# Pair products of a recommendation tower: 24 features on each side, in-trio pairs on VectorE, one step of 18 gathers

**Trace summary.** How to read it: one execution, slowest core, us unless ns; L and a number is a source line. 1 busy time by engine, 2 the same in 40 slices (tenths; PEclk the granted TensorE clock), 3 DMA queues, 4 the chain that set the end, 5 groups by cost and what they waited for, 6 DMA issues and landing times.

```text
span 388.5 us, 8107 instructions
## 1 busy us (share of the span) xinstructions
PE 375.3 (97%) x3088; PEld 362.0 (93%) x3088; DVE 234.2 (60%) x720; ACT 158.6 (41%) x289; POOL 271.2 (70%) x289
## 2 busy tenths in 40 slices
PE   6799999899999999999999999999999999999987
PEld 6698999789999999999999999999999999999876
DVE  2599993996449754657446773757447763760120
ACT  2244534134443343344444334434443434435522
POOL 6777777777777777777777777777777777774020
PEclk9999999999999999999999999999999999999999
DMA  6987368553527245443526353453537254431220
GB/s 169 276 231 200 84 173 217 152 108 81 143 72 164 78 129 101 108 124 68 154 69 155 74 145 89 122 107 96 126 76 165 70 136 93 121 74 49 57 57 3
DMA packets 50234, 45.80 MB, mean 118 GB/s; under 512 B 30635, under 2 KB 42176, under 8 KB 50196
## 3 DMA queue, kind: packets, MB, share of 16 engines
q0 software_dynamic: 9024, 18.48, 19.7%
q1 hardware_dynamic: 28630, 16.12, 15.7%
q10 hardware_dynamic: 12542, 10.69, 11.9%
HBM read 39.27 MB, written 5.98 MB: 116 GB/s over the span
## 4 chain that ended last, share of the span: by engine, by line
PE 84%; DMA 8%; DVE 4%; SPq 1%; issue 1%; ACT 1%; DVEq 0%
PE shared L683 31%; PE prods L771 24%; PE shared L695 10%; PE shared L717 7%; PE turned L755 7%; DVE onehot L617 3%; DMA pids<-in_pick_ids 2%; PE shared L679 2%; DMA features<-in_tbl 2%; PE prods L695 2%; DMA hid<-in_w_pairs 1%; DMA products<-in_tbl 1%; DMA scratch<-products 1%; PE shared L744 1%; SPq L324 1%
## 5 line engine op out<-in xcount | busy, mean ns | idle before, releaser
L350 POOL DMA_INDIRECT rows<-in_tbl,gids x278 | 267.9, 963 | 85.8 <-issue 81.7
L617 DVE TENSOR_SCALAR onehot<-pids,row_id 125x256 fp32r<-125x256 int32 x568 | 177.4, 386 | 89.9 <-PE shared L683 78.4
L683 PE MATMUL shared<-onehot,halves 125*128 125x256 f32 x1120 | 148.5, 287 | 2.8 <-DVE onehot L617 2.8
L683 PEld LDWEIGHTS shared<-onehot,halves 125*128 125x128 f32 x1120 | 138.5, 191 | 5.3 <-ACT features L462 3.2
L771 PEld LDWEIGHTS prods<-features 128*108 128x108 f32 x1024 | 100.1, 175 | 2.4 <-issue 1.0
L771 PE MATMUL prods<-features 128*108 128x108 f32 x1024 | 101.0, 258 | 1.0 <-issue 0.5
L495 ACT COPY products<-prods 108x864 f32<-108x864 f32 x64 | 56.3, 880 | 51.2 <-PE prods L771 51.2
L462 ACT COPY features<-shared 128x256 f32<-128x256 f32 x77 | 28.7, 373 | 110.9 <-PE shared L683 96.0
L695 PE MATMUL shared<-x_half,w_half 128*128 128x256 f32 (+1 forms) x336 | 45.9, 286 | 0.0
L695 PEld LDWEIGHTS shared<-x_half,w_half 128*128 128x128 f32 (+1 forms) x336 | 42.1, 191 | 0.0
L484 ACT COPY features<-turned 128x512 f32<-128x512 f32 (+2 forms) x80 | 39.4, 532 | 3.5 <-issue 2.0
(11 more groups left out here) (44 smaller groups left out, 126.5 us busy)
## 6 DMA issues: line engine op xcount, KB each, us to landing
pids<-in_pick_ids ACTq DMA_DIRECT2D x71, 128.0 KB
scratch<-products SPq DMA_DIRECT2D x62, 91.1 KB
rows<-in_tbl,gids POOLq DMA_INDIRECT x278
x<-scratch SPq DMA_DIRECT2D x46, 52.0 KB
products<-in_tbl SPq DMA_DIRECT2D x5, 448.0 KB
features<-in_tbl SPq DMA_DIRECT2D x3, 448.0 KB
x<-in_bottom_t SPq DMA_DIRECT2D x8, 128.0 KB, 3.5
x<-scratch SPq DMA_DIRECT2D x46, 6.5 KB
```

What stands on the lines that cost most here:

```text
L350: pool.indirect_dma_start(rows[:, q % ROW_SLOTS, j * DIM:(j + 1) * DIM], None, tables[f][:, :], bass.IndirectOffsetOnAxis(ap=gids[:, s, t ...
L617: nc.vector.tensor_scalar(onehot[0:PICK_PART, w % ONEHOT_RING, :], ids[0:PICK_PART, :], row_id[0:PICK_PART, c:c + 1], None, ALU.is_equal). ...
L683: last = nc.tensor.matmul(dst, halves[0:PICK_PART, n, c, half, :], onehot[0:PICK_PART, (g * PICK_CHUNKS + c) % ONEHOT_RING, :], start=(hal ...
```

**Old kernel.**

| what | before |
|---|---|
| time, median of 3 runs | 389.74 us (389.26 to 391.26) |
| the profiled execution's own time | 390.32 us |
| span of the profile | 388.5 us |
| TensorE matmul busy | 375.3 us, 97% |
| VectorE busy | 234.2 us, 60% |
| ScalarE busy | 158.6 us, 41% |
| GpSimd busy | 271.2 us, 70% |
| GpSimd, 278 gathers (L350) | 267.9 us busy, 85.8 us idle before them, 81.7 of it "issue"; the last starts at 354.1 us |
| TensorE busy in the first 50 us, in the next 50 us | 44.04 us, 46.54 us |
| TensorE busy in every 50 us from 100 to 350 us | 50.00 us |
| VectorE busy in the first 50 us | 37.97 us |
| chain that ended last | PE 84%, DMA 8%, DVE 4% |

**Computes.**

```python
# 27 embedding tables of 1000 to 125000 rows x 128 floats; ids (2048, 27); all fp32
e = stack([tbl_f[ids[:, f]] for f in range(27)], axis=1)           # (2048, 27, 128)
inter = einsum('bfd,bgd->bfg', e, e).reshape(2048, 27 * 27)
x = inter[:, TRIL_IDX]                                             # 351 pairs i > j
z = concatenate([bottom, x], axis=1)
h = concatenate([z, bottom], axis=1)                               # 128 + 351 + 128 = 607
h = maximum(h @ W_top1 + b_top1, 0)                                # 512
h = maximum(h @ W_top2 + b_top2, 0)                                # 256
y = h @ W_top3                                                     # (2048, 1)
```

**Patch.** Three of the gathered features (slots 0 to 2) are left off the left operand of each pair product, and three others (slots 24 to 26) off the right operand, so it is 96 x 96 and not 108 x 108. The six pairs inside these two trios are then missing: VectorE multiplies the gathered rows, with the samples on the partitions, and adds them up; the six dots of a tile go through a DRAM scratch of their own, transposed by the DMA, into layer 1's third pair chunk. The products of a tile are written to the scratch by eight DMAs (before: four) and read by eight, and one more for the dots (before: six). Steps with an 18th gather in place of a pick: step 4 alone (before: steps 3, 4, 5).

```diff
-GATHERED_TOO = range(3, 6)
+GATHERED_TOO = range(4, 5)
 GATHERED = [f for f in range(FEATURES) if f not in PICKED] + PICKED[:1]
-SLOTS = GATHERED + PICKED[1:]
+TURN_WIDTH = 4
+SLOTS = GATHERED[:TURN_WIDTH] + GATHERED[2 * TURN_WIDTH:] + PICKED[1:] + GATHERED[TURN_WIDTH:2 * TURN_WIDTH]
+OUTER = 3
+INNER = FEATURES - OUTER
+OUTER_FIRST = [0, TURN_WIDTH - OUTER]
+OUTER_PAIRS = [(0, 1), (1, 2), (0, 2)]
...
-PROD_ROWS = FEATURES * QUADS
+PROD_ROWS = INNER * QUADS
...
-PAIR_READS = [[(0, c + 1, LONG, LONG_STRIDE),
-               (LONG, (7, 7 + CUT * CUT_STRIDE, 14)[c], CUT, CUT_STRIDE)] for c in range(CHUNKS)]
+PAIR_READS = [[(TOP + r, LONG, LONG_STRIDE) for r in (1, 2, 3)],
+              [(TOP + 4, LONG, LONG_STRIDE), (SIDE, INNER * OUTER, 1)],
+              [(TOP + 5, LONG, LONG_STRIDE), (0, TOP, 1), (TOP + 11, 10, 22)]]
...
-        def write_scratch(queue, tile, quads, written):
+        def write_core(queue, tile, quads, written):
             for g in quads:
+                dst = scratch[tile % TILES, g, 0:SIDE, :].rearrange("(i j) m -> i j m", i=INNER)
+                queue.dma_start(dst, products[g:PROD_ROWS:QUADS, g, 0:CORE, :]).then_inc(written, 16)
+        def write_side(queue, tile, quads, written):
+            for g in quads:
+                dst = scratch[tile % TILES, g, SIDE:INNER * INNER, :].rearrange("(i j) m -> i j m", i=INNER)
+                queue.dma_start(dst, products[g:PROD_ROWS:QUADS, g, CORE:INNER, :]).then_inc(written, 16)
...
+        def write_dots(queue, tile):
+            queue.wait_ge(dots_ready, (tile + 1) * len(OUTER_FIRST))
+            queue.dma_start(dots_scratch[tile % TILES, :, :].rearrange("e p -> p e"), dots[:, tile % TILES, :],
+                            allow_slow_non_contiguous=True
+                            ).then_inc(dots_written, 16)
+        def read_dots(queue, tile, loaded):
+            queue.wait_ge(dots_written, 16 * (tile + 1))
...
                     if j == 0 and q >= ROW_SLOTS:
                         pool.wait_ge(turned_full, q - ROW_SLOTS + 1)
+                        if group < len(OUTER_FIRST):
+                            pool.wait_ge(dots_multiplied, before * len(OUTER_FIRST) + group + 1)
...
+            def make_dots(tile):
+                n = len(OUTER_PAIRS)
+                for i, first in enumerate(OUTER_FIRST):
+                    q, turn = tile * TURNS + i, tile * len(OUTER_FIRST) + i
+                    wait_rows(dve, q)
...
+                    nc.vector.tensor_tensor(multiplied[:, 0:n - 1, :], rows_of[:, 0:n - 1, :], rows_of[:, 1:n, :], ALU.mult)
+                    nc.vector.tensor_tensor(multiplied[:, n - 1, :], rows_of[:, 0, :], rows_of[:, n - 1, :], ALU.mult
+                                            ).then_inc(dots_multiplied, 1)
+                    dve.wait_ge(dots_multiplied, turn + 1)
...
+                    nc.vector.tensor_reduce(dots[:, tile % TILES, n * i:n * i + n], multiplied[:, :, :], AXIS_X, ALU.add
+                                            ).then_inc(dots_ready, 1)
...
             for s in range(1, STEPS):
...
+                    make_step_onehots(s, AHEAD, AHEAD + 1)
+                    make_dots(TILES * s)
+                    make_step_onehots(s, AHEAD + 1, NP)
                 split_unit(s - 1)
                 if s > 1:
                     weigh(s - 2)
-                make_step_onehots(s + 1, 0, AHEAD)
+                make_step_onehots(s + 1, 0, 1)
+                make_dots(TILES * s + 1)
+                make_step_onehots(s + 1, 1, AHEAD)
...
-                    nc.tensor.matmul(prods[q % 2][0:PROD_ROWS, j, 0:PROD_ROWS], group, group,
-                                     start=True, stop=True)
+                    nc.tensor.matmul(prods[q % 2][0:PROD_ROWS, j, 0:PROD_ROWS], group[:, 0:PROD_ROWS],
+                                     group[:, OUTER * QUADS:FEATURES * QUADS], start=True, stop=True)
```

More of the change, by code:

```diff
@@ L41, with place_of_group @@
 PICKED = [f for f in range(FEATURES) if ROWS[f] == PICK_ROWS][:NP]
-GATHERED_TOO = range(3, 6)
+GATHERED_TOO = range(4, 5)
 GATHERED = [f for f in range(FEATURES) if f not in PICKED] + PICKED[:1]
-SLOTS = GATHERED + PICKED[1:]
 NG = len(GATHERED)
+TURN_WIDTH = 4
+SLOTS = GATHERED[:TURN_WIDTH] + GATHERED[2 * TURN_WIDTH:] + PICKED[1:] + GATHERED[TURN_WIDTH:2 * TURN_WIDTH]
+OUTER = 3
+INNER = FEATURES - OUTER
+PICK_PLACE_0 = NG - 1 - TURN_WIDTH
+OUTER_FIRST = [0, TURN_WIDTH - OUTER]
+OUTER_PAIRS = [(0, 1), (1, 2), (0, 2)]
+DOTS = len(OUTER_FIRST) * len(OUTER_PAIRS)
+def place_of_group(i):
+    return FEATURES - TURN_WIDTH if i == 1 else 0 if i == 0 else TURN_WIDTH * (i - 1)
 def gathers(tile):
@@ L98 @@
 CHUNKS = 3
-LONG, LONG_STRIDE = 104, 7
-CUT, CUT_STRIDE = 13, 28
-PAIRS_PER_CHUNK = LONG + CUT
-PAIR_READS = [[(0, c + 1, LONG, LONG_STRIDE),
-               (LONG, (7, 7 + CUT * CUT_STRIDE, 14)[c], CUT, CUT_STRIDE)] for c in range(CHUNKS)]
-READS_PER_CHUNK = len(PAIR_READS[0])
+CORE = INNER - OUTER
+SIDE = INNER * CORE
+TOP = OUTER * CORE
+LONG, LONG_STRIDE = 40, 11
+PAIR_READS = [[(TOP + r, LONG, LONG_STRIDE) for r in (1, 2, 3)],
+              [(TOP + 4, LONG, LONG_STRIDE), (SIDE, INNER * OUTER, 1)],
+              [(TOP + 5, LONG, LONG_STRIDE), (0, TOP, 1), (TOP + 11, 10, 22)]]
+PARTS_BEFORE = [0, 0, DOTS]
+READS = [len(reads) + (c == CHUNKS - 1) for c, reads in enumerate(PAIR_READS)]
+USED = [before + sum(n for _, n, _ in reads) for before, reads in zip(PARTS_BEFORE, PAIR_READS)]
+PAIRS_PER_CHUNK = max(USED)
 FLAT = 768
@@ L111 @@
 UNITS = BATCH // UNIT
-TURN_WIDTH = 4
 TURNS = -(-NG // TURN_WIDTH)
@@ L174, in pair_rows, with row, places, used_rows @@
 def pair_rows():
-    def row(entry):
-        i, j = divmod(entry, FEATURES)
+    def row(i, j):
         hi, lo = max(SLOTS[i], SLOTS[j]), min(SLOTS[i], SLOTS[j])
         return DIM + hi * (hi - 1) // 2 + lo
-    return [row(start + stride * i) for reads in PAIR_READS for _, start, n, stride in reads for i in range(n)]
+    def places(entry):
+        if entry < SIDE:
+            return entry // CORE, OUTER + entry % CORE
+        return (entry - SIDE) // OUTER, INNER + (entry - SIDE) % OUTER
+    rows = []
+    for c, reads in enumerate(PAIR_READS):
+        if c == CHUNKS - 1:
+            rows += [row(first + i, first + j) for first in (0, INNER) for i, j in OUTER_PAIRS]
+        rows += [row(*places(first + step * i)) for first, n, step in reads for i in range(n)]
+        rows += [DIM] * (PAIRS_PER_CHUNK - USED[c])
+    return rows
+def used_rows(c):
+    return slice(0, DIM if c == 0 else USED[c - 1])
 def build(nc, gather_ids, pick_ids, bottom_t, tables, w_bottom, w_pairs, b1, w2, b2, w3, out):
     fp32, f32r, i32 = mybir.dt.float32, mybir.dt.float32r, mybir.dt.int32
-    ALU, ACT = mybir.AluOpType, mybir.ActivationFunctionType
+    ALU, ACT, AXIS_X = mybir.AluOpType, mybir.ActivationFunctionType, mybir.AxisListType.X
     ctx = ExitStack()
@@ L203, in build @@
         halves = sb("halves", [128, NP, PICK_CHUNKS, HALVES, DIM], f32r)
-        products = sb("products", [128, QUADS, FEATURES, GROUPS], fp32)
+        products = sb("products", [128, QUADS, INNER, GROUPS], fp32)
+        multiplied = sb("multiplied", [128, len(OUTER_PAIRS), DIM], fp32)
+        dots = sb("dots", [128, TILES, DOTS], fp32)
         x1 = sb("x1", [128, KC1, UNIT], fp32)
@@ L244, in build @@
         scratch = nc.dram_tensor("scratch", (TILES, QUADS, FLAT, GROUPS), fp32, kind="Internal").ap()
+        dots_scratch = nc.dram_tensor("dots_scratch", (TILES, DOTS, 128), fp32, kind="Internal").ap()
         gids_loaded = sem("gids_loaded")
@@ L277, in build @@
         prods_free = sem("prods_free")
+        dots_multiplied = sem("dots_multiplied")
+        dots_ready = sem("dots_ready")
+        dots_written = sem("dots_written")
         scratch_written = sem("scratch_written")
         last_written_sp = sem("last_written_sp")
+        last_written_act = sem("last_written_act")
         last_written_pool = sem("last_written_pool")
@@ L291, in wait_splits @@
             queue.wait_ge(low_ready, max(SPLITS[n] for n in range(NP) if STAGE[n] in stages))
-        PAIR_LOADS = UNIT_TILES * CHUNKS * READS_PER_CHUNK
+        PAIR_LOADS = UNIT_TILES * sum(READS)
         WEIGHT_LOADS = 4
@@ L301, in pids_of, with wait_rows @@
             return pids[:, use % PIDS_RING, :], pids_loaded[use % PIDS_RING], 16 * (use // PIDS_RING + 1)
-        def write_scratch(queue, tile, quads, written):
+        def wait_rows(queue, q):
+            queue.wait_ge(gathered[q % ROW_SLOTS], 16 * sum(turn_width(*divmod(p, TURNS))
+                                                            for p in range(q % ROW_SLOTS, q + 1, ROW_SLOTS)))
+        def write_core(queue, tile, quads, written):
             for g in quads:
-                dst = scratch[tile % TILES, g, 0:FEATURES * FEATURES, :].rearrange("(i j) m -> i j m", i=FEATURES)
-                queue.dma_start(dst, products[g:PROD_ROWS:QUADS, g, :, :]).then_inc(written, 16)
```

(89 more changed lines are left out.)

**Effect.** New time over old: 1.140, so slower.

The changed kernel takes 445.1 us (443.2 to 445.58), the kernel before 389.91 us in the same comparison: ratio 1.140, 95% interval 1.136 to 1.145. The profiled execution took 445.58 us, its span is 443.8 us, 55.3 us longer than before.

What follows compares the result with a forecast made beforehand. The prediction took TensorE to bound the kernel, with GpSimd close behind. Its sum was 389.7 - 7.5 + 1.5 + 1.5 + 1.2, about 386 us, range 381 to 392 us.

Steps and rivals of the forecast that it cites:

- The other rival: Theory B in the experiments: SyncE's 8 writes and 9 reads lengthen the round trip; four writes should give 395 to 415 us.
- at 0.73 and 0.44 us of issue each: Path over the scratch: 8 writes for 4 and 9 reads for 6, priced by issue; pairs land 3 to 4 us later.
- Scattered dots: Slower side: with extra writes and reads, split waits 5 us or more, TensorE 2 us in seven steps; 394 us, slower 0.20.
- 11.2 us forecast: Pair products on TensorE: 96 columns for 108, 87.7 ns an instruction instead of 98.6, saving 11.2 us.
- The two picks that came back: TensorE: 16 matmuls of 133 ns each, 4.2 us, less four transposes of 0.14 us, so 3.7 us added.
- VectorE's turns: VectorE: 32 turns of dots at about 1.1 us each, falling into its 89.9 us of waiting in the steady steps.
- GpSimd did not take over: GpSimd loses four gathers, 5 us; with a few microseconds of room it should not become the bound.
- not 7.5: Net on TensorE, the bounding engine, from smaller products and returned picks: 7.5 us less.
- the 1 to 1.5 us forecast: Tail: the same path over the scratch is open there and gives back 1 to 1.5 us.
- allowed 1.5 us for it: All steps: later pairs against slack of about 1.2 us, 2.2 us more with a tenth pick; 1.5 us given back.
- the 1.5 us allowed for the start: First 50 us, where VectorE is busy 38 us: two tiles of dots should cost TensorE 1 to 2 us.

**Why the prediction was wrong.**

The prediction was 386 us, range 381 to 392 us, and the kernel took 445.1 us.

**Main cause.** The write of the six dots per sample, transposed by the DMA: 768 floats per tile, each a packet of its own, 128 of them side by side in each 512 bytes. The floats themselves take 0.4 us of each DMA engine, but what comes behind them is held up: in the 3 us behind one of these writes, twelve gather packets of 4 KB took 3.1 us each, where such a packet took at most 0.30 us in the mean before, and then no packet of any queue started for 2.5 us. The id loads, the pairs' round trip and the gathers come late, VectorE waits 34.7 us for ids (10.6 us before), TensorE stands for 54.2 us (13.2 us before), and its granted clock falls to 0.95. Three measurements show it: that write alone, put into the kernel before, makes it 437.0 us; with the dots written in rows of 24 bytes and all else of the change in place it takes 399.6 us; the same 768 four-byte writes, 512 bytes apart, put into the kernel before leave it at 390.0 us (one run). The other rival, the doubled writes of the products, is small beside it: with four writes for a tile in place of eight, and the dots left as in the change, the kernel took 432.6 us in one run.

Of the 55.7 us between the profiled spans with the dots (443.8 us) and without them (388.1 us), 35.7 us are idle time of TensorE (54.2 against 18.5 us) and 20.0 us are busy time (389.6 against 369.6 us) for the same 3116 instructions, at a granted clock of 0.95 against 0.99. These are times of the profiled executions; the split is an account of where the time went, not a further cause.

**The step that failed.** The prediction charged a DMA with its issue on SyncE, "at 0.73 and 0.44 us of issue each", and the dots with VectorE's time. It had no term for what a write does to the other queues; the runs put 45.5 us in its place (445.1 us with the dots as single floats side by side, 399.6 us with them in rows). "Scattered dots" stood only in the way to the slower side, as a later split for 394 us; the mechanism there was a longer path of the pairs, and it missed that gathers and id loads slow as well. The rows that it used could not have priced this, since the kernel before has no such write; the diff showed it, in a transposing access pattern marked as slow and non-contiguous, and the range should have been wider for it.

The Trainium skill, "DMA: Bandwidth & Descriptors", section "Rules for kernel authors", states that a strided last dimension becomes one descriptor for each element. The trace agrees: the write adds 12,544 packets to the kernel before (50234 to 62778) in 16 tiles, 784 for each, which are its 768 floats and 16 more. Its section "Specifications" puts the smallest transfer for line rate at 512 bytes and says that below it the engine does a read-modify-write. By that alone the four-byte writes that lie apart should be as bad as those side by side; the kernel before took 390.0 us with the former and 437.0 us with the latter, so size alone does not decide here. No run here shows a read-modify-write itself.

**Terms that held.** The products took 90.8 us in the kernel without the dots, against 101.0 us: 10.2 us saved of the 11.2 us forecast, 88.7 ns an instruction and not 87.7. The two picks that came back cost 152.9 - 148.5 = 4.4 us, as against 4.2 us. VectorE's turns took 1.06 us each (271.1 - 237.3 = 33.8 us for 32), forecast 1.1 us. GpSimd did not take over; it stood 111.3 us before its gathers in the changed kernel (85.8 us before), and waited there 16.3 us for TensorE's turns and 14.8 us for something that the profile can't name.

**Terms that were mis-sized.** Even with no dots at all the kernel took 389.5 us, not under 386 us. TensorE's busy time fell by 5.7 us (375.3 to 369.6), not 7.5, and its idle time rose by 5.3 us (13.2 to 18.5). In the tail about 1.8 us of the 2.1 us won go, since ScalarE issues three scratch writes for 3.1 us ahead of layer 1's result; that is a little more than the 1 to 1.5 us forecast, by a way that the prediction did not see. In the first 100 us TensorE is busy 87.7 us where it was 90.6 us; which of the new waits does that was not isolated. In the steady steps the eight writes cost little. The prediction let the pairs land 3 to 4 us later and allowed 1.5 us for it; without the dots the split of step 4 starts 2.1 us later (217.14 against 215.02 us), and TensorE then stands 0.55 us for VectorE's part of the output layer. Step 4, which has 18 gathers in both kernels, takes 42.5 us from write to write (203.14 to 245.66) against 43.0 us (202.78 to 245.80), so 0.5 us of the 1.3 us that its products save arrive; an earlier step, where a pick came back, is 0.5 us longer (139.01 to 182.46 against 138.43 to 181.35), which is about what 1.9 us of pick less 1.3 us of products give. The dots themselves, with their rows of 24 bytes, cost 10.1 us (399.6 against 389.5), not the 1.5 us allowed for the start. They fall mostly in the first 100 us: TensorE gets through 565 matmul instructions there, and through 637 without the dots, while from 100 to 350 us it is 2242 and 2234. VectorE is busy 37.7 and 41.5 us in those first two stretches of 50 us, and 37.0 and 39.2 us without the dots. How much of the 10.1 us is VectorE's order and how much these still small and neighbouring writes (their gathers' share is 21.0%, against 19.7%) is open.

**What to carry to other kernels.**

A DMA that nobody waits for is not free: before adding one, look at what a packet of it is and where neighbouring packets land, and check the other queues' time per packet in the stretch behind it, and not in the stretch in which the tiny packets themselves run. Do not transpose tiny results by writing single floats side by side into DRAM. Of the forms tried here, writing the floats 512 bytes apart and reading single floats cost nothing that one run each can show. To write rows and let the read do the transposing is the form to try next; no run here has the two together. And when a change saves time on the bounding engine, look at the last microseconds as well: a queue that takes over part of the tail's writes can hold back the copy for which the next layer waits.

**What was unexpected of the hardware.**

3 KB of four-byte writes per tile, 48 KB in all, cost a kernel 47 us (390.2 to 437.0 us) when 128 of them share each 512 bytes, and 0.3 us when each stands 512 bytes from the next, with the same 62778 packets. 768 four-byte reads per tile cost nothing measurable (388.95 against 389.69 us, one run each). In the changed kernel the last such write, issued at 413.23 us, had landed only at 422.75 us, 9.5 us later, although no packet of any queue started from 417.5 us to 422.7 us, and it held up SyncE's queue behind it. With the dots in rows the same step took 1.6 us (issued at 376.51 us, the read behind it at 378.07 us). The chain of waits of the changed kernel:

```profile
413.23 9.50 DMA dots_scratch<-dots
422.75 0.75 SPq L397
```

GpSimd's two writes of products in the last tile suffered with it. Number, KB each and median us from issue to landing, in the changed kernel (412 to 423 us) and with the dots in rows (376 to 380 us):

```profile
scratch<-products POOLq DMA_DIRECT2D x2, 63.0 KB, 9.8
```

```profile
scratch<-products POOLq DMA_DIRECT2D x2, 63.0 KB, 2.0
```
